# The stationary float32 matmuls of a graph-attention and expert kernel, issued as four strips of 32 weight columns

**Trace summary.** The page is one execution under the profiler, slowest core; times in us unless marked ns, Lnnn a source line. Parts: engine busy times, 40 slices in busy tenths (PEclk is TensorE's granted clock), DMA queues, the critical chain, the costliest instruction groups (busy, mean ns, idle before and its releaser), DMA issues.

```text
span 134.4 us, 2284 instructions
## 1 busy us (share of the span) xinstructions
PE 128.3 (95%) x889; PEld 104.6 (78%) x889; DVE 103.1 (77%) x178; ACT 81.5 (61%) x129; POOL 22.9 (17%) x46
## 2 busy tenths in 40 slices
PE   6699999799999999999999999999999999999992
PEld 2399996596886989988998977676979686658881
DVE  0645999861995797877598659998897998979771
ACT  3045657326966106457973367979893798797700
POOL 7201050999600000000000000000000068000000
DMA  4999999989999999999999999999987000000012
GB/s 111 423 429 429 411 422 412 424 317 414 427 412 429 354 351 422 410 414 373 357 248 269 390 424 424 412 422 412 397 332 312 10 0 0 0 2 0 5 37 81
DMA packets 6718, 40.05 MB, mean 298 GB/s; under 512 B 1242, under 2 KB 1690, under 8 KB 2100
## 3 DMA queue, kind: packets, MB, share of 16 engines
q1 hardware_dynamic: 6068, 38.48, 72.1%
q10 hardware_dynamic: 640, 1.43, 4.3%
HBM read 39.51 MB, written 0.39 MB: 297 GB/s over the span
## 4 chain that ended last, share of the span: by engine, by line
issue 56%; DMA 10%; POOL 9%; PE 9%; DVE 5%; POOLq 4%; ACT 2%; SPq 2%; DVEq 0%
DMA ring<-weights 10%; POOL hid_all L385 9%; POOLq L69 4%; PE acc L936 2%; PE acc L939 2%; PE acc L938 2%; DVE w_lo L688 2%; SPq L333 1%; DVE w_lo L693 1%; ACT hid_all L470 1%; ACT w_hi L421 1%; PE stat L938 1%; PE stat L936 1%; PE stat L939 1%; ACT hid_all L464 1%
## 5 line engine op out<-in xcount | busy, mean ns | idle before, releaser
L683 DVE TENSOR_TENSOR w_lo<-ring,w_hi 128x2048 fp32r<-128x2048 f32 x14 | 31.8, 2284 | 4.0 <-ACT w_hi L405 4.0
L405 ACT CAST w_hi<-ring 128x2048 fp32r<-128x2048 f32 x14 | 26.2, 1902 | 0.0
L936 PE MATMUL acc<-w_hi,a_hi 128*96 128x512 f32 (+1 forms) x48 | 18.4, 384 | 0.0
L939 PE MATMUL acc<-w_hi,a_lo 128*96 128x512 f32 (+1 forms) x48 | 18.0, 375 | 0.0
L938 PE MATMUL acc<-w_lo,a_hi 128*96 128x512 f32 (+1 forms) x48 | 17.9, 374 | 0.0
L390 POOL TENSOR_TENSOR rstd_n<-rscr_n,mhalf 96x1 f32<-96x1 f32 x1 | 4.7, 4748 | 73.0 <-DVE rscr_n L834 73.0
L911 PEld LDWEIGHTS acc<-k,ring 128*128 128x128 f32 x128 | 14.8, 192 | 0.2
L911 PEld LDWEIGHTS acc<-q,ring 128*128 128x128 f32 x128 | 14.8, 192 | 0.2
L911 PE MATMUL acc<-k,ring 128*128 128x96 f32 x128 | 14.9, 275 | 0.0
L911 PE MATMUL acc<-q,ring 128*128 128x96 f32 x128 | 14.9, 274 | 0.0
L688 DVE TENSOR_TENSOR w_lo<-ring,w_hi 128x1024 fp32r<-128x1024 f32 x10 | 13.1, 1310 | 0.7 <-ACT w_hi L421 0.5
(11 more groups left out here) (189 smaller groups left out, 234.1 us busy)
## 6 DMA issues: line engine op xcount, KB each, us to landing
ring<-weights SPq DMA_DIRECT2D x36, 1024.0 KB, 11.5
x_all<-x ACTq DMA_DIRECT2D x1, 384.0 KB, 7.3
hid_all<-bo ACTq DMA_DIRECT2D x1, 384.0 KB, 10.2
b_all<-b ACTq DMA_DIRECT2D x1, 384.0 KB, 8.8
q<-xT SPq DMA_DIRECT2D x1, 240.0 KB, 3.3
out<-v2n_all SPq DMA_DIRECT2D x1, 192.0 KB, 2.1
out<-v2n_all SPq DMA_DIRECT2D x2, 96.0 KB, 1.7
q<-xT ACTq DMA_DIRECT2D x1, 144.0 KB, 3.4
```

Of the source, the lines that this page charges most:

```text
L405: act.copy(w_hi[:, parts_of(c)], ring[:, c % RING]).then_inc(hi_done, 1)
L683: dve.tensor_tensor(w_lo[:, parts_of(c)], ring[:, c % RING], w_hi[:, parts_of(c)].bitcast(F32), ALU.subtract).then_inc(lo_done, 1)
L936: nc.tensor.matmul(out_, hi[:, kt], w_hi[:, parts_of(c), i, first:end], start=(m != W2 and kg == 0 and i == 0), stop=False)
L939: last = nc.tensor.matmul(out_, lo[:, kt], w_hi[:, parts_of(c), i, first:end], start=False, stop=(kg == 1 and i == KG - 1))
```

**Old kernel.**

| | before |
|---|---|
| time, median of 3 runs | 137.01 us (136.03 to 137.42) |
| the profiled execution | 136.15 us, its span 134.4 us |
| TensorE matmul busy | 128.3 us (95%), 889 records |
| TensorE weight load busy | 104.6 us (78%), 889 records |
| VectorE / ScalarE / GpSimd busy | 103.1 / 81.5 / 22.9 us |
| DMA | 40.05 MB, mean 298 GB/s |
| granted TensorE clock | 1.00 |

**Reference program.**

```python
def gnn(x, ...):                      # x: 96 x 1024, float32
    q = x @ wq.T + bq;   k = x @ wk.T + bk;   v = x @ wv.T + bv
    q2 = (q @ wiq.T + biq)            # 16 heads of 64
    k2 = (k @ wik.T + bik)
    v2 = (v @ wiv.T + biv)
    scores = einsum('hnd,hmd->hnm', q2, k2) * scale + mask
    out = einsum('hnm,hmd->hnd', softmax(scores), v2)
    return out @ wo.T + bo

x = x + gnn(layernorm(x), ...)
x = x + ffn(layernorm(x), ...)        # 8 experts of 128, top 2, weights W1 and W2
```

**Patch.** In `stationary_chunk` each matmul of 128 weight columns becomes four of 32. The moving operand is the same for all four; the outputs go to partitions 0, 32, 64 and 96 on of the same PSUM columns. The data, the sums and the single semaphore increment after the last matmul stay as they are. The 320 passes on the line become 1280.

```diff
+STRIP = 32
...
                     for kt in range(KT):
                         if t == 0:
                             ready(kt)
-                        last = nc.tensor.matmul(acc_of(c)[:, N * t:N * (t + 1)], w[:, t, kt],
-                                                rhs[:, kt], start=(kt == 0), stop=(kt == KT - 1))
+                        for j in range(0, P, STRIP):
+                            last = nc.tensor.matmul(acc_of(c)[j:j + STRIP, N * t:N * (t + 1)], w[:, t, kt, j:j + STRIP],
+                                                    rhs[:, kt], start=(kt == 0), stop=(kt == KT - 1))
                 last.then_inc(chunk_done, 1)
```

**Outcome.** Run time went up by 7.1%.

The change makes the kernel slower: 147.12 us (145.34 to 148.73, 4 runs) against 136.93 us before (the three runs of the table and a fourth), a ratio of 1.0709 with a 95% interval of [1.0591, 1.0827]. The profiled execution is the longest of the four (148.73 us, span 147.0 us), so its 12.6 us over the span before are 2.4 more than the medians differ by.

What follows compares the result with a forecast made beforehand. TensorE was taken to bound 30 us to 80 us. 256 passes x 0.020 = 5.1 us saved, about 1 us added for changes between wide and strip work, net 4 to 5 us: likeliest 132.8 us, range 129 to 141 us.

Steps and rivals of the forecast that it cites:

- TensorE bounds the stretch: From 30 us to 80 us TensorE is busy in all 10 of every 10 us, VectorE in 6.9 to 7.7.
- weights run ahead of use: Weight transfers run ahead of their use, so nearly all of the net 4 to 5 us saved reaches the kernel time.
- strips run side by side: In stationary matmuls, strips load and stream side by side: four taken at 0.095 us against about 0.115 per wide pass.
- The changes from wide to strip work: Each change between wide and strip work costs about 0.1 us twice; for seven stretches about 1 us added.
- one steady pace, valid for as long as there is work: Every stationary pass between 27 us and 76 us gains the same 0.020 us, 5.1 us in all.
- 256 passes: Stationary weight passes between 27 us and 76 us, of 320; the gain of the 64 before 14 us counts as lost.
- a row of 16 passes in the attention: At line 1083, 64-partition halves written in turn: 16 passes in 0.88 us, 0.042 us each, 0.085 per pair.
- The strongest way to the other side: Sequencer can't supply four loads and matmuls in 0.115 us: 0.042 a strip, 13.6 us more, near 151 us; slower chance 0.23.
- all but a little of the gain passes on: Of net 4 to 5 us nearly all shortens the kernel: transfers run ahead, VectorE at 7.7 of 10 has room.

**Why the prediction was wrong.**

- **The main cause.** TensorE uses up its instructions faster than they are fetched beside the weight stream. In four strips a block of 256 instructions lasts 2.6 us. The changed kernel has 13.4 us of gaps in which TensorE waited for no data and no other engine; they stand whole multiples of about 255 instructions apart, each ends 2.2 to 2.7 us after a packet of the instruction queue began, and the kernel takes 147.12 us against 136.93. With the later 28 weight transfers left out, the same strips have no such gap once the stream is over, and take 134.44 us (one run); the wide kernel with the same transfers left out takes 137.04 us, as it does with them (137.06). With the transfers kept and a slower pace (the strips two at a time, the same number of instructions, 4.5 us a chunk and not 2.8) the gaps are 1.7 us in all. The Trainium skill, "Runtime: NRT & Kernel Launch", section "Instruction fetch mechanics", says that instructions are fetched in 16 KiB blocks of 256; the 14 packets of 16,384 bytes and the steps of 255 agree. It also says that the fetch is hidden because dispatch is slower than the refill; here, with 0.0103 us per instruction and the DMA busy, it isn't hidden, and the measurement decides.
- **That TensorE bounds the stretch and that weights run ahead of use**: right. Leaving 28 transfers out moved the wide kernel by no more than its noise (137.04 against 137.06 us).
- **That strips run side by side**: right, and better than forecast. I took 0.095 us for four strips in place of a wide pass of 0.115 us; the trace has 0.082 us, and the wide pass was 0.112. An uninterrupted chunk takes 2.8 us and not 3.6. The changes from wide to strip work, which I had put at about 1 us in all, cost 0.7 us from the start of chunk 6 on. Chunks and changes together would save 5.4 us, somewhat more than the 4 to 5 forecast. The Trainium skill, "TensorE: Matmul & The Clock Gate", section "Part 3: Packing small matmuls — row/col tiling", says that outputs on distinct groups of 32 partitions let matmuls run concurrently; the trace agrees, with four strips in 0.082 us.
- **The step that failed: one steady pace, valid for as long as there is work.** The forecast gave each of 256 passes the same gain of 0.020 us. That pace was read off a row of 16 passes in the attention, which are 32 instructions, and says nothing on the supply of 256 and more in a row. TensorE did keep the pace, but in bursts, between gaps of 1.3 to 2.8 us. The sum had no term for the supply of instructions; it came to 13.4 us.
- **The strongest way to the other side** was named with the wrong form. I had the sequencer too slow to supply each strip, 0.042 us for each and 151 us at the end. In the rows of 46 strips and more a strip took 0.020 to 0.021 us; supply failed in blocks. That 147 us lies near those 151 is luck, and the upper bound of 141 us was too low: it allowed for a somewhat slower strip, not for one that stops.
- **The clock** was no part of the forecast. Right behind the two longest gaps, 2.4 and 2.8 us, it fell from its higher level of 2.4 GHz to 1.2 GHz (granted clock 0.50), for about 3 us of lost time in all; behind the shorter gaps it stayed at 2.4 GHz.
- **That all but a little of the gain passes on**: only half right. With two strips of 64 columns, which have no gaps, the chunks save the same 6 us and the kernel gains 2.8 (133.56 against 136.35 us, ratio 0.9801 [0.974, 0.9862]). Three waits for VectorE of 0.33, 0.92 and 0.45 us take 1.7 of the rest, the changes between wide and strip work and the restarts after these waits 1.0, and chunk 6 (the third stationary chunk and the first after 27 us) starts 0.6 us later. VectorE, busy in up to 7.7 of every 10 us, has room on average and none at those three places.

**What to carry to other kernels.**

Cutting a matmul into strips costs instructions, and instructions come through the same DMA engines as the weights (here 14 packets, 0.6% of the time of the 16 engines, and late all the same): ask how long a block of 256 lasts at the new pace, and whether the stream leaves the fetch that time. Take the fewest strips that reach the floor: here two strips of 64 and four of 32 both take 0.082 us, the two with a third of the extra instructions (640 and not 1,920 loads and matmuls more than wide). A pace read from a short burst is no pace for a long one.

**What the runs showed that I had not expected.**

- A gap of TensorE that is put down to "issue" and returns every 255 or so loads and matmuls is its instruction fetch. The packet takes about 1 us (880 to 1095 ns in the changed kernel between 30 and 85 us), and TensorE goes on 2.2 to 2.7 us after the packet began. The weight stream doesn't make the packet longer; it makes it begin later, a median of 2.8 us after TensorE came to the block before, where most began within 0.9 us once the stream was over.
- In plain float32, a wide pass of 128 weight columns (0.112 us) is bound by its load and not by its 96 moving columns: with narrower loads side by side the same work takes 0.082 us, alike for two of 64 and four of 32. That these 0.082 us are the moving columns is argued, since no run changed their number.
- When two pairs of strips follow each other on different partitions, their passes overlap at the change: 4.5 us a chunk where two pairs one after the other would have needed 64 x 0.0825 = 5.3 us. Matmuls even start out of program order there: around 75.1 us, between two chunks, six passes of the later one start before the last six of the earlier one have all started.
